# A recommender tower: turning x0 on VectorE instead of TensorE, with one bank fewer for VectorE

**Profiler page.** The page is one execution under the profiler, slowest core; times in us unless marked ns, Lnnn a source line. Parts: engine busy times, 40 slices in busy tenths (PEclk is TensorE's granted clock), DMA queues, the critical chain, the costliest instruction groups (busy, mean ns, idle before and its releaser), DMA issues.

```text
span 684.4 us, 10304 instructions
## 1 busy us (share of the span) xinstructions
PE 661.9 (97%) x2644; PEld 486.8 (71%) x2644; DVE 529.6 (77%) x1376; ACT 444.2 (65%) x1537; POOL 465.7 (68%) x406
## 2 busy tenths in 40 slices
PE   0999999999999999999899999999999999999998
PEld 0576767677777777676677776777777776767776
DVE  2578988988888989898864567888889898989910
ACT  1285857777777778685743554777777786858811
POOL 6787877878687868686753465686868685536610
DMA  7132255332313121322213002223131222210000
GB/s 238 48 97 52 74 168 167 96 86 52 89 50 91 47 67 47 69 70 55 75 50 89 2 17 51 75 52 90 49 92 42 57 61 60 71 42 2 0 1 0
DMA packets 54897, 45.20 MB, mean 66 GB/s; under 512 B 35264, under 2 KB 37944, under 8 KB 54584
## 3 DMA queue, kind: packets, MB, share of 16 engines
q1 hardware_dynamic: 48659, 39.74, 21.0%
q0 software_dynamic: 5632, 1.33, 2.2%
q10 hardware_dynamic: 549, 3.48, 1.5%
HBM read 9.31 MB, written 0.00 MB: 14 GB/s over the span
## 4 chain that ended last, share of the span: by engine, by line
PE 96%; DMA 2%; DVE 1%; ACT 1%; issue 0%; ACTq 0%
PE ps_y L324 22%; PE ps_y L325 22%; PE ps_y L326 22%; PE ps_x L307 14%; PE ps_tail L335 5%; PE ps_z L355 5%; DMA gram<-k 2%; PE ps_y L408 1%; PE ps_tail L348 1%; PE ps_y L292 1%; PE ps_y L468 1%; PE ps_z L393 1%; PE ps_z L366 0%; PE ps_z L361 0%; DVE sums L488 0%; PE ps_z L400 0%
## 5 line engine op out<-in xcount | busy, mean ns | idle before, releaser
L488 DVE SCALAR_TENSOR_TENSOR sums<-ps_y,x_g,sums 128x128 f32<-128x128 f32 x1152 | 319.6, 346 | 105.0 <-PE ps_y L326 96.6
L760 POOL TENSOR_TENSOR sums<-sums,scaled 128x512 f32<-128x512 f32 x224 | 289.3, 1292 | 140.5 <-ACT scaled L594 127.3
L594 ACT ACTIVATE scaled<-ps_y,x_g 128x128 f32<-128x128 f32 x896 | 254.0, 387 | 105.4 <-PE ps_y L326 105.4
L324 PE MATMUL ps_y<-k_hi,x_hi 128*128 128x512 f32 x640 | 315.2, 493 | 1.0 <-DVE x_lo L523 1.0
L325 PE MATMUL ps_y<-k_lo,x_hi 128*128 128x512 f32 x640 | 253.6, 396 | 0.0
L326 PE MATMUL ps_y<-k_hi,x_lo 128*128 128x512 f32 x640 | 252.1, 394 | 0.0
L728 POOL DMA_INDIRECT rows_in<-table,idx x176 | 175.6, 997 | 43.9 <-issue 35.8
L594 ACT ACTIVATE sums<-ps_y,x_g 128x128 f32<-128x128 f32 x512 | 146.6, 372 | 77.7 <-PE ps_y L326 76.8
L324 PEld LDWEIGHTS ps_y<-k_hi,x_hi 128*128 128x128 f32 x640 | 120.2, 188 | 52.3 <-issue 20.5
L325 PEld LDWEIGHTS ps_y<-k_lo,x_hi 128*128 128x128 f32 x640 | 120.6, 188 | 48.3 <-issue 22.9
L326 PEld LDWEIGHTS ps_y<-k_hi,x_lo 128*128 128x128 f32 x640 | 120.5, 188 | 29.5
(11 more groups left out here) (69 smaller groups left out, 158.2 us busy)
## 6 DMA issues: line engine op xcount, KB each, us to landing
second<-x_t SPq DMA_DIRECT2D x108, 240.0 KB, 3.3
first<-x_t SPq DMA_DIRECT2D x45, 80.0 KB
rows_in<-table,idx POOLq DMA_INDIRECT x176, 2.4
gram<-k ACTq DMA_DIRECT2D x1, 2560.0 KB, 13.3
k_sb<-k SPq DMA_DIRECT2D x1, 2560.0 KB, 10.3
x_t<-x_t SPq DMA_DIRECT2D x28, 80.0 KB
blocks<-x_g SPq DMA_DIRECT2D x128, 10.0 KB
x_t<-rows_in SPq DMA_DIRECT2D x28, 27.5 KB
```

The lines of the kernel that those rows point to most:

```text
L324: pe.matmul(y[:], hi, k1_hi[:, ks], start=True, stop=False)
L488: dve.scalar_tensor_tensor(out=acc, in0=y, scalar=s, in1=acc, op0=ALU.mult, op1=ALU.add).then_inc(mac_done, 1)
L594: ins = act.activation(dst[:, i * H:(i + 1) * H], ps_y[q % YR][:, i * H:(i + 1) * H], ACT.Copy, scale=x0_g[:, g % GR * DG + j, n * MB + i: ...
L760: pool.tensor_tensor(dst, dst, scaled[:, add % SR, :], ALU.add).then_inc(pool_added, 1)
```

**Old kernel.**

| | us |
|---|---|
| median of 3 runs | 687.15 |
| the profiled execution's own time | 686.53 |
| its span | 684.4 |
| TensorE busy (97% of the span) | 661.9 |
| VectorE busy (77%) | 529.6 |
| GpSimd busy (68%) | 465.7 |
| ScalarE busy (65%) | 444.2 |
| TensorE's share of the chain of waits that ended last | 96% |

**Computes.**

```python
x = x0                                        # [b, 40, 16]
for k in (k0, k1, k2):                        # 128 outputs each
    x = jnp.einsum('bhd,bmd,ohm->bod', x, x0, k)
    outputs.append(jnp.sum(x, axis=-1))
z = jnp.concatenate(outputs, axis=1)          # [b, 384]
h = jnp.concatenate([z, dense_ctx], axis=1)   # [b, 400]
h = jnp.maximum(h @ W_top1 + b_top1, 0.0)     # 512
h = jnp.maximum(h @ W_top2 + b_top2, 0.0)     # 256
y = h @ W_top3
```

**Modification.** The four TensorE transposes per group and ScalarE's copy of them stay for the first group alone. For every other group VectorE makes x0_g with eight transposes of 32-row blocks, straight from the rows of x0_t in SBUF, after the banks 20, 22, 24, 26, 28, 29, 30 and 31 of the group before; x0_g grows from 40 to 64 columns per tile to hold whole blocks. VectorE reads 17 banks of a group (4, 4, 5, 4 over the tiles) where it read 18 (5, 4, 5, 4). The DMAs that lay the blocks move to the end of each round of SyncE's queue. y_sb now shares a tensor with dense_sb. Grams are issued one by one in the same places.

```diff
-READERS = ("SVSVSVSVSV", "SVSSVSSVSV")
-OWNER = "".join(READERS[j % 2] for j in range(DG))
+READERS = ("SVSSVSSVSV", "SVSSVSSVSV", "SVSVSVSVSV", "SVSSVSSVSV")
+OWNER = "".join(READERS)
...
+QUAD = 32
...
-X0B_Q = [12 if g == TURN + 1 else 8 for g in range(G)]
+X0G_Q = (20, 22, 24, 26, 28, 29, 30, 31)
...
+XW = 2 * QUAD
+NQD = P // QUAD
+TURNS = 2 * NQD
...
-        x0_g = sb("x0_g", [P, GR * DG, M])
+        x0_g = sb("x0_g", [P, GR * DG, XW])
...
             def scatter(g):
                 sp.wait_ge(gathered[g % 2], 16 * TG * (g // 2 + 1))
-                sp.wait_ge(x0g_full, g - 1)
+                if g == 2:
+                    sp.wait_ge(x0g_full, 1)
+                sp.wait_ge(x0g_ready, 1 + (g - 2) * TURNS)
...
             def lay_blocks(g):
-                sp.wait_ge(x0g_ready, g + 1)
+                sp.wait_ge(x0g_ready, 1 + g * TURNS)
...
                 if g + 1 < G:
                     for t in range(SLOTS, NPAIR):
                         load_second(g + 1, t)
-                    lay_blocks(g + 1)
...
                     for t in range(1, SLOTS):
                         load_second(g + 2, t)
+                if g + 1 < G:
+                    lay_blocks(g + 1)
...
-                pe.wait_ge(x0g_ready, x0_groups)
+                pe.wait_ge(x0g_ready, 1)
...
-                    if g + 1 < G and q == X0B_Q[g]:
-                        x0_blocks(g + 1, grams)
-                        x0_groups = g + 2
...
+            def x0_turn(g, i):
+                half, i = i // NQD, i % NQD
+                if g == 1:
+                    dve.wait_ge(x0_copied, 2)
+                else:
+                    dve.wait_ge(x0m_in, 16 * SH * (g - 1))
+                    dve.wait_ge(x0r_in, 16 * SH * (g - 1))
+                if g >= GR:
+                    dve.wait_ge(mac_done, (g - GR + 1) * NV * MB)
+                    dve.wait_ge(scaled_ready, (g - GR + 1) * NS)
+                    dve.wait_ge(blocks_in[g % 2], 16 * KB * (g // 2 - 1))
+                k0 = g % GR * DG
+                rows = slice(half * QUAD, (half + 1) * QUAD)
+                src = x0_t[rows, g % 2, :].rearrange("m (k i c) -> m k i c", k=DG, c=QUAD)[:, :, i, :]
+                dst = x0_g[i * QUAD:(i + 1) * QUAD, k0:k0 + DG, half * QUAD:(half + 1) * QUAD]
+                dve.transpose(dst, src).then_inc(x0g_ready, 1)
...
+                    if g + 1 < G and q in X0G_Q:
+                        x0_turn(g + 1, X0G_Q.index(q))
...
-                    if g + 1 < G and q == X0B_Q[g] + 2:
-                        x0g_out(g + 1)
```

More of the change, by code:

```diff
@@ L106, in build @@
         mask = sb("mask", [P, KB])
-        dense_sb = sb("dense_sb", [ND, B])
+        dense_y = sb("dense_y", [2 * QUAD, B])
+        dense_sb, y_sb = dense_y[0:ND], dense_y[QUAD:QUAD + 1]
         ids_sb = sb("ids_sb", [ROWS, G * TG], I32)
@@ L129, in build @@
         h2_sb = sb("h2_sb", [P, O2, HB])
-        y_sb = sb("y_sb", [1, B])
         k1_stage = gram[:].rearrange("h m b -> h (m b)")[:, 0:M * H]
@@ L247, in lay_blocks @@
                     sp.dma_start(blocks[own, g % 2, :, i * GM:i * GM + M],
-                                 x0_g[own, k0:k0 + DG, :]).then_inc(blocks_in[g % 2], 16)
+                                 x0_g[own, k0:k0 + DG, 0:M]).then_inc(blocks_in[g % 2], 16)
             def store_y(h):
@@ L326, in bank, with gram_block @@
                 pe.matmul(y[:], lo, k1_hi[:, ks], start=False, stop=True).then_inc(full, 1)
-            def gram_block(n, x0_groups):
+            def gram_block(n):
                 g, k = n // DG, n % DG
@@ L336, in gram_block, with x0_blocks @@
                           start=True, stop=True).then_inc(gram_full, 1)
[L338 to L346, removed]
+            def x0_blocks():
+                pe.wait_ge(x0_copied, 1)
                 for k in range(DG):
-                    ins = pe.transpose(ps_tail[:, k * M:(k + 1) * M], x0_t[0:M, g % 2, k * P:(k + 1) * P], ident[0:M, 0:M])
+                    ins = pe.transpose(ps_tail[:, k * M:(k + 1) * M], x0_t[0:M, 0, k * P:(k + 1) * P], ident[0:M, 0:M])
                 ins.then_inc(x0g_full, 1)
@@ L402, in mlp3 @@
                 ins.then_inc(y_full, 1)
-            grams = 0
             pe.wait_ge(pairs_ready, 1)
@@ L417, in _ @@
                 pair_matmul(0, t)
-            x0_blocks(0, 0)
+            x0_blocks()
             for g in range(G):
-                x0_groups = g + 1
                 for q in range(NQ):
@@ L426, in _ @@
                         pair_matmul(g + 1, PAIR_Q.index(q))
-                    if g + 1 < G and q == X0B_Q[g]:
-                        x0_blocks(g + 1, grams)
-                        x0_groups = g + 2
                     for at, n in GRAM[g]:
                         if at == q:
-                            gram_block(n, x0_groups)
-                            grams = n + 1
+                            gram_block(n)
                     if g == TURN and 0 <= q - LAYER3_Q < LAYER3_STEPS:
@@ L446, in _ @@
                             mlp3(0, O2)
-            gram_block(NT - 2, G)
+            gram_block(NT - 2)
             for o in range(O1):
@@ L454, in _ @@
                 mlp1_z0(1, o, ps_h1[o][:, 0:HB])
-            gram_block(NT - 1, G)
+            gram_block(NT - 1)
             pe.wait_ge(y_ready, 1)
@@ L554, in _ @@
             for g in range(G):
-                dve.wait_ge(x0g_ready, g + 1)
+                dve.wait_ge(x0g_ready, 1 + g * TURNS)
                 for q in range(NQ):
@@ L600, in x0_out, with x0g_out @@
                 act.activation(x0_t[:, g, :], src[:], ACT.Copy).then_inc(x0_copied, 1)
[L602 to L609, removed]
+            def x0g_out():
+                act.wait_ge(x0g_full, 1)
+                act.activation(x0_g[:, 0:DG, 0:M], ps_tail[:, 0:DG * M].rearrange("p (k m) -> p k m", k=DG),
                                ACT.Copy).then_inc(x0g_ready, 1)
@@ L677, in _ @@
             x1_high(0)
-            x0g_out(0)
+            x0g_out()
             act.wait_ge(pairs_ready, 1)
             for g in range(G):
-                act.wait_ge(x0g_ready, g + 1)
+                act.wait_ge(x0g_ready, 1 + g * TURNS)
                 for q in range(NQ):
```

**Effect.** Change in run time: -1.6%.

The changed kernel takes 675.82 us (median of four, 675.39 to 676.05) beside 686.77 us for the kernel before, a ratio of 0.9836 with a 95% interval of 0.9815 to 0.9856: 11 us faster. The forecast was 677.5 us.

A forecast was written before the change was run, and what follows sets the result against it. TensorE was taken to bound the kernel wherever the change acts. 687.15 - 8.5 - 1.6 = 677.1 us, with 0.5 us added for small stalls; predicted 677.5 us, range 675 to 681.5.

The forecast's parts named there:

- TensorE bounds the kernel: In a steady stretch of 66 us TensorE is busy all 66, so whatever leaves its queue shortens the run.
- 8.5 us for the transposes' place in TensorE's queue: Four x0 transposes leave TensorE in each of 15 groups: 0.56 us a group, 8.5 us in all.
- 1.6 us for the wait of the middle gram: At the middle turn a gram stood 1.6 us behind ScalarE's copy from a shared bank; that wait goes.
- VectorE absorbs the transposes: Eight transposes a group on VectorE, estimated 2.3 us, fit its idle time; 0.5 us added for small stalls.
- The bank given to ScalarE pays for the transposes: The bank gives VectorE 1.1 us back a group; a net 1.2 us fits in 4.5 us idle.
- Laying the blocks last is harmless: Laying the blocks last delays them by some 10 us, but they are first used half a group later.
- The way to a slower time: Transposes near 0.7 us each put VectorE over 5 us behind; 1.8 us lost a group, about 704 us; slower 0.04.

**Why the prediction was right.**

**TensorE bounds the kernel, and what leaves its queue comes off the time: right.** In a steady stretch of 66 us it is busy all 66, before and after. The main cause of the 11 us is its four small transposes in each of 15 groups: put back as dead work into the changed kernel, with VectorE's transposes kept, they brought the time from 675.8 to 684.4 us.

**8.5 us for the transposes' place in TensorE's queue, 0.56 us in each of 15 groups: right.** The distance between the bank matmuls around the place fell from 1.03 to 0.46 us and plain groups from 36.8 to 36.25. The dead transposes cost 8.6 us; by the profiled execution some 0.7 of it is not queue time but lies in the first two groups, where TensorE also waited for VectorE. The place has to be read from starts: the four transposes are drawn 0.44 us long, and the distance that they open is 0.57.

**1.6 us for the wait of the middle gram behind ScalarE's copy of the transposes, which used the same PSUM bank: right in mechanism, 0.3 us too small.** With only that group's transposes moved behind the gram, the kernel before ran at 685.0 beside 686.7 us, and that group was 1.88 us shorter.

**VectorE absorbs the transposes, with 0.5 us added for small stalls: right that it absorbs them, wrong in the 0.5.** The new work was put at 0.28 us a transpose, 2.3 us a group; it measured 0.30 as the mean of one and 0.31 in added busy time, 2.5 us a group. VectorE went to 94% of a steady stretch, and TensorE's weight loads for the banks waited 0.4 us for its reads in the whole run, where it had been 0.9; in the last group the new division of banks even took away a stall of 0.25 us. The missing stalls (0.5), this 0.25, the 0.3 above and a start that was 0.4 us earlier in the profiled execution come to 1.45 of the 1.7 us between the forecast 677.5 and the measured 675.8. The start isn't the change's work: in the seven kernels here, whose work up to there is the same, the first bank began anywhere from 32.95 to 34.21 us.

**The bank given to ScalarE pays for the transposes: right, and closer than forecast.** The forecast set 4.5 us of VectorE's idle time in a group against a net 1.2 us of new work, so 3.3 would be spare. In the changed kernel 2.5 were left of a group. The bank gave back only 0.9 us (14.4 us of busy time over 16 groups) where 1.1 was forecast, the transposes took the 2.5, and the group itself is 0.56 us shorter, which the forecast left out. With VectorE reading 18 banks of a group as before, beside the transposes, it was 96% busy in the steady stretch and TensorE lost 0.25 us in a plain group, 679.9 us in all. A share under 100% was no proof of slack: the loss stands where VectorE comes out of a reduction with three banks to read. The new division without the transposes' removal gave 685.9 beside 686.7 us, within the noise. So it is hardly a source of the gain, but about 3 of the 11 us would be lost without it.

**Laying the blocks last is harmless: right, but the forecast had priced only half of it.** It asked whether the blocks, the copies of x0_g that the grams read, come in time, and they do. It didn't ask what the old place in SyncE's queue would have cost once the blocks wait for VectorE's last transpose after bank 31: with it the changed kernel took 719.1 us, since the scatter and the loads of the next x0 stood behind it.

**The way to a slower time, a transpose as dear as a 512-wide operation (0.7 us), 704 us in all: it did not come.** A transpose took 0.30 us. The 1.8 us a group on which the 704 rests had no working beside it.

**What to carry to other kernels.**

Where one engine is full from end to end, small work on it costs the distance that it opens between the starts of its neighbours, not its drawn length, and moving it to an engine at 88% can be free; but make room there first, and look at the tile where a long operation is followed by several banks, since 96% of the steady stretch (95% of a whole group) already cost 0.25 us a group here. When a transfer's source is made later than before, move the transfer too: in a queue that works in order, everything behind it inherits the wait, and here the old place cost 43 us. Two uses of one PSUM bank are also a dependency between their copies, and moving one of them a few places took away a 1.9 us stall.

**What the runs showed of the hardware.**

**TensorE's clock after a stall.** With the block-laying DMAs at their old place TensorE stood 12.9 us, and when it went on, its clock was at the lower level. Windows of that run around the stall (the granted clock is the third number from the end), and bank matmuls behind it in the chain of waits:

```profile
120.00:135.00 15.00, 2.35 (x11) 1.55 (x9) 1.92 (x6) 1.42 (x5) 2.40 (x3) 0.70 0.52 121
135.00:140.00 5.00, 4.71 (x12) 3.60 (x12) 5.00 (x12) 4.14 (x16) 4.32 (x4) 0.54 0.47 137
140.00:148.00 8.00, 8.00 (x30) 5.31 (x29) 6.01 (x20) 4.35 (x16) 5.60 (x6) 1.00 0.25 61
```

```profile
136.08 0.43 PE ps_y L331
136.51 0.43 PE ps_y L332
136.94 0.43 PE ps_y L330
```

Bank matmuls start 0.43 us apart at 1.2 GHz instead of 0.23 at 2.4. From 140 us on the granted clock is 1.00 again. The Trainium skill, "TensorE: Matmul & The Clock Gate", section "What's actually happening", says that the array's clock is gated to half when the engine has been idle and released by activity; this trace agrees: idle for 12.9 us, it went on at 0.50 and came back to 1.00 while it worked. The clock fell four more times in this run, near 290, 331, 553 and 594 us, behind waits of 2.15, 3.09, 2.88 and 2.74 us. Over the run TensorE's busy time is 663.8 us instead of 652.5 with the same instructions, 11.3 us more; with the 34.0 us of waits that is 45.3, and the spans differ by 45.4. Summed over windows of 1 us, the clock missing in the five falls while TensorE was busy comes to 8.8 of the 11.3 us. The other 2.5 are not taken apart; 12 waits that each cost some 0.2 us more than their bracket, as the one at the middle turn did, would make as much.

**A fall without any idle time.** In the profiled execution of the changed kernel with the old division of banks, TensorE shows busy throughout and the clock still falls, behind the last banks, to 0.58 and 0.57 over the 4 us from 646. Unlike the falls above, this one has no idle time ahead of it, so this trace does not bear out idle time as the only thing that halves the clock. Windows, and the same matmuls in its timeline:

```profile
644.00:646.00 2.00, 2.00 (x9) 1.26 (x8) 0.51 (x3) 0.48 (x2) 1.75 (x2) 1.00 0.00 0
646.00:648.00 2.00, 2.00 (x6) 1.65 (x6) 1.88 (x1) 0.00 (x0) 0.00 (x0) 0.58 0.00 0
648.00:650.00 2.00, 2.00 (x6) 1.35 (x4) 0.00 (x0) 0.00 (x0) 0.00 (x0) 0.57 0.00 0
```

```profile
644.54 1.56 PE L361 MATMUL ps_y<-dense_y,w1d_sb 16*128 16x256 f32 x6
646.03 0.98 PE L366 MATMUL ps_x<-z_sb,w_sb 128*128 128x256 f32 x2
646.80 2.77 PE L366 MATMUL ps_y<-z_sb,w_sb 128*128 128x256 f32 x6
```

In the changed kernel the last row takes 1.46 us. The profiled executions with the dead transposes and with the moved middle turn fell in the same place. Ahead of the fall run eight matmuls of only 16 rows (two more stand before the rows shown); the changed kernel ran the same ones with no fall behind them, so they are at most part of the cause, which no run here isolates. From the last bank to the end it is 36.4 us in the three profiled executions that had it and 34.9 in the changed kernel and before: 1.5 us. That it has nothing to do with what those kernels changed is likely, as other executions of the same kernels had a granted clock of 1.00 throughout; the kernel before had one of 0.998 in its slowest execution too, 688.31 us. It is a part of the spread within their times.
